# A two-layer transformer block on eight cores: another ending for layer 1's attention, a moved low-rank branch, and matmuls that only occupy TensorE

## The chip, the cores and the metric

The kernel runs on the eight NeuronCores of one Trainium2 chip. Each core runs the same program on its own inputs and nothing is exchanged between cores. The metric is the device time in microseconds of the slowest of the eight cores. Below, "records" are what the profiler writes for one instruction: a float32 matmul of 512 columns leaves two matmul records, a matmul with operands in the packed formats fp32r or bf16 leaves one.

## The reference

Two layers are applied to x of shape (2, 1024, 512). The part that this change touches is layer 1. With xn the layer norm of x:

```python
x = x + L1_attn(xn) + L1_ffn(xn)

# L1_attn: 32 query heads of 16, 8 key/value heads, rotary embedding, causal mask
scores = einsum('bqhd,bkhd->bhqk', xq, xk) / sqrt(16)        # -inf above the diagonal
out = einsum('bhqk,bkhd->bqhd', softmax(scores), xv).reshape(b, s, 512)
return out @ Wo

# L1_ffn: a dense product, a bias, and a routed low-rank branch (8 experts of rank 16, top 2)
base = x @ W_base.T + b_base
w    = top-2 weights of softmax(x @ W_router.T), renormalised
lora = einsum('ter,eor,te->to', einsum('td,erd->ter', x, lora_A), lora_B, w) * 2
return base + lora
```

## The kernel before, in words

**Tiling.** A core owns one batch's 1024 tokens in an order of its own and returns 256 of them (`OWN`, two blocks of 128, `OT = 2`). Layer 0 and layer 1's projections run first. In layer 1 the eight key/value groups are taken in four pairs (`PAIRS`); the two groups of a pair lie in partitions 0 to 63 and 64 to 127, so their score matmuls use one half of TensorE's rows each.

**The items.** Before a pair's softmax, the largest score of every query is found: `ITEMS1` is a list of 16 "row" items for a pair (a score matmul for all keys of 128 queries, line 1601, then a masked maximum on VectorE, line 1259), and then one "turn" (a transpose, line 1594, and two VectorE operations that make minus the maximum in two parts, lines 1099 and 1101). SyncE then copies the maxima into the pair's query slot with four DMAs (line 661), and the pair's first score tile waits for these DMAs. Row items write bank 4 when small and bank 5 and 6 when large (early ones also 2 and 3), so a row's matmul waits until VectorE has read the last row in the same bank.

**The ahead stretch.** The first 23 items (`AHEAD1`) run before any softmax tile. TensorE takes them between the last two of the eight matmuls of the dense product (`base`, line 1504). In the same stretch VectorE first makes the router's weights (lines 1215 to 1239, the "gate"), and behind the 23 items TensorE transposes the weighted low-rank activations (line 1679), ScalarE copies them, and TensorE multiplies them by lora_B into the banks of the dense product (line 1682). VectorE adds the two banks to the residual (line 1281).

**The tile loop.** 96 tiles (`TILES1`, 24 for a pair) follow, each a score matmul (line 1618, on the diagonal a second one with the mask, line 1621), an exponential on ScalarE (line 1001) and, one key block behind, the product with the values (line 1636). The remaining 45 items are spread over the first 64 tiles by `items1_behind`. Everything on an engine runs in program order; there is no scheduler. When a pair is done, ScalarE copies its heads out of bank 7 (line 994), and nine DMAs move them: one takes the sums of the softmax, eight take the heads into the layout of the output product (lines 668 and 675). VectorE inverts the sums (line 1267), TensorE spreads them over partitions (`sums1`, line 1651), VectorE multiplies (line 1272), and TensorE multiplies by Wo (`output1`, line 1660). For pairs 0 to 2 this lies in the later part of the loop (`NORM1_AT`, `OUT1_AT`), for the last pair behind it. Two additions (line 1295) and two DMAs (line 701) end the kernel.

Of the kernel before, what the change touches and what calls it, by code (L numbers as in the profile page):

```python
# [5 lines left out]
ALU = mybir.AluOpType  # L6
# [8 lines left out]
P = 128  # L15
# [11 lines left out]
HG = 4  # L27
# [182 lines left out]
def build(nc, x, wq0, bq0, wk0, bk0, wv0, bv0, wo0, bo0, wgu, wdn, wq1, wk1, wv1, wo1,  # L210
          wbase, bbase, wrt, la, lb, rcos, rsin, qmask, kmask, out):
    ctx = ExitStack()
    with ctx:
# [200 lines left out]
        inv1 = inv[:, 0, :]  # L414

# [71 lines left out]
        def _(sp):  # L487
# [168 lines left out]
            def max_rows1(p):  # L656
                sp.wait_ge(item1_done, TURN1_AT[p] + 1)
                for e in range(2):
# [5 lines left out]
            def store_o1(p):  # L664
# [5 lines left out]
                for e in range(2):  # L670
                    for h in range(HG):
                        r = HALF * e + DH * h
                        if p == PAIRS - 1 and e:
                            continue
                        sp.dma_start(oT1[r:r + DH, p, :], o_sb[p % 2][32 * h:32 * h + DH, e * OWN:(e + 1) * OWN]).then_inc(o_out1[p % 2], 16)
# [22 lines left out]
            store_o1(PAIRS - 1)  # L698
            for o in range(OT):
# [121 lines left out]
        def _(act):  # L821
# [163 lines left out]
            for o in range(OT):  # L985
                act.wait_ge(hwT_ready, o + 1)
                act.activation(hwT[:, o, :], bank(3)[:, 0:P], ACT.Copy).then_inc(hwT_done, 1)
# [8 lines left out]
            for at, (p, kt, c, e) in enumerate(TILES1):  # L996
# [5 lines left out]
                if at % PAIR_TILES == 1 and p:  # L1002
                    copy_o1(p - 1)
            copy_o1(PAIRS - 1)
            act.wait_ge(o1_copied, PAIRS)
            for h in range(HG):
                r = HALF + DH * h
                act.dma_start(oT1[r:r + DH, PAIRS - 1, :],
                              o_sb[(PAIRS - 1) % 2][32 * h:32 * h + DH, OWN:2 * OWN]).then_inc(o_out1[(PAIRS - 1) % 2], 16)

        @block.vector
        def _(dve):
# [205 lines left out]
            for o in range(OT):  # L1218
                chained(dve.max_index(topi[:, o, :], top[:, o, :], lg[:, o, :]))
            wait_chain()  # L1220
            chained(dve.tensor_copy(topf, topi[:, :, 0:2]))
            dve.wait_ge(gap_done, 2)
            chained(dve.tensor_scalar(esum, egap, 1.0, None, ALU.add))
            wait_chain()
            chained(dve.reciprocal(winv, esum))
            wait_chain()
            chained(dve.tensor_scalar(wt1, winv, 2.0, None, ALU.mult))
            wait_chain()
            chained(dve.tensor_tensor(wt2, wt1, egap, ALU.mult))
            wait_chain()  # L1230
            for o in range(OT):
                chained(dve.tensor_scalar(gate1[:, o, :], iota8[:, :], topf[:, o, 0:1], wt1[:, o:o + 1], ALU.is_equal, ALU.mult))
                chained(dve.tensor_scalar(gate2[:, o, :], iota8[:, :], topf[:, o, 1:2], wt2[:, o:o + 1], ALU.is_equal, ALU.mult))
            wait_chain()
            chained(dve.tensor_tensor(gates, gate1, gate2, ALU.add))
            wait_chain()
            for o in range(OT):
                g = gates[:, o, :].rearrange("p (e o) -> p e o", o=1).to_broadcast([P, E, R])
                dve.tensor_tensor(hw[:, o, :].rearrange("p (e r) -> p e r", e=E),
                                  hl[:, o, 0:E * R].rearrange("p (e r) -> p e r", e=E), g, ALU.mult).then_inc(hw_done, 1)  # L1240

# [48 lines left out]
            invert1(KC - 1)  # L1290
            normalise1(KC - 1)
# [6 lines left out]
        def _(pe):  # L1298
# [201 lines left out]

            def base(i):

                o, k = divmod(i, KC)
                pe.matmul(bank(o), own_tile(k, o), w_base[k], start=k == 0, stop=False)
# [253 lines left out]
```

## Time and profile before

| What | Value |
|---|---|
| Time before, median of 3 runs | 813.83 us (807.87 to 813.89) |
| The profiled execution's own time | 821.44 us |
| Its span (slowest core, core 5) | 819.6 us |
| Spans of the eight cores | 798.7 to 819.6 us |
| TensorE busy | 762.9 us, 93% of the span |
| VectorE, ScalarE, GpSimdE busy | 62%, 50%, 17% |
| The chain that ended last | 85% TensorE, 5% ScalarE, 4% VectorE |

A busy TensorE is not one at its peak: matmuls are pipelined, and each record includes its way through the array. The granted clock (PEclk) is the share of TensorE's full 2.4 GHz that it was given; 0.50 is 1.2 GHz. Layer 1's ahead stretch begins at about 708 us on core 5, the tile loop at 732 us, and the loop's last value product ends at 804.9 us.

### The profile page before, as it was taken

Reading aid. Unit: us, or ns where it says so; the run is one execution under the profiler, and the core shown is the slowest. Engines: PE = TensorE matmul, PEld = TensorE weight load, DVE = VectorE, ACT = ScalarE, POOL = GpSimd, SP = SyncE. Lnnn points to the kernel's source line nnn. Section 1 sums busy time; section 2 is a strip of 40 time slices with the busy share of each in tenths; the row PEclk is TensorE's granted clock in tenths of the full one; section 3 lists DMA queues with packets and bytes.
Section 4 is the critical chain, followed back from the end, with each engine's and each line's share of the span. In section 5 each row is a group of like instructions: output and inputs, shape, how many; then the busy total and the mean of one; then the engine's idle time right before and its main releaser. Section 6 shows DMA issues by size and latency. Waiting matters only on the chain.

```text
span 819.6 us, 10986 instructions; the slowest of 8 cores (798.7 to 819.6 us)
## 1 busy us (share of the span) xinstructions
PE 762.9 (93%) x4162; PEld 429.1 (52%) x4162; DVE 511.3 (62%) x673; ACT 408.4 (50%) x775; POOL 142.2 (17%) x119
## 2 busy tenths in 40 slices
PE   3999999999999999999999999999998989888895
PEld 2778777767777534333333334444433465535542
DVE  5422365465456688888888887756865027867631
ACT  3442212212221388777777777755767632126551
POOL 2253333223435302000000100100001011120000
PEclk9888888889999999999999999999999979869897
DMA  8469644555432250000000000000000041730000
GB/s 223 123 165 197 133 112 108 119 125 130 104 78 52 56 156 8 8 9 8 8 9 8 8 9 8 8 2 9 7 8 3 7 134 53 160 59 9 9 9 34
DMA packets 52340, 50.78 MB, mean 62 GB/s; under 512 B 9760, under 2 KB 36960, under 8 KB 52288
## 3 DMA queue, kind: packets, MB, share of 16 engines
q1 hardware_dynamic: 52160, 50.01, 24.9%
q8 instruction: 33, 0.54, 0.3%
q14 instruction: 19, 0.16, 0.1%
q10 hardware_dynamic: 128, 0.07, 0.0%
HBM read 39.47 MB, written 6.95 MB: 57 GB/s over the span
## 4 chain that ended last, share of the span: by engine, by line
PE 85%; ACT 5%; DVE 4%; issue 3%; DMA 1%; SPq 1%; POOL 0%; ACTq 0%; DVEq 0%
PE ps L1547 15%; PE ps L1476 14%; PE ps L1407 12%; PE ps L1301 11%; PE ps L1302 10%; PE ps L1303 10%; ACT buffer L951 3%; PE ps L1636 2%; PE ps L1618 2%; PE ps L1601 2%; PE ps L1363 1%; PE ps L1660 1%; PE ps L1523 1%; DVE buffer L1110 1%; PE ps L1312 1%
## 5 line engine op out<-in xcount | busy, mean ns | idle before, releaser
L1110 DVE TENSOR_REDUCE buffer<-ps 128x1 f32<-128x1024 f32 x256 | 303.3, 1219 | 93.2 <-PE ps L1407 92.2
L951 ACT ACTIVATE buffer<-ps 128x512 f32<-128x512 f32 x512 | 268.5, 601 | 107.6 <-PE ps L1476 107.5
L1476 PE MATMUL ps<-buffer 64*128 64x512 f32 x512 | 168.3, 470 | 10.5 <-ACT buffer L951 10.3
L1407 PE MATMUL ps<-buffer 64*128 64x512 f32 x512 | 163.2, 426 | 2.4 <-DVE buffer L1110 2.4
L724 POOL TENSOR_TENSOR buffer<-buffer 128x512 fp32r<-128x512 f32 (+5 forms) x58 | 103.1, 1793 | 314.5 <-ACT buffer L835 140.3
L1476 PEld LDWEIGHTS ps<-buffer 64*128 64x128 f32 x512 | 67.8, 184 | 158.6 <-ACT buffer L951 138.4
L1301 PE MATMUL ps<-buffer 128*128 128x512 f32 (+2 forms) x336 | 144.0, 429 | 3.0 <-POOL buffer L724 1.5
L1302 PE MATMUL ps<-buffer 128*128 128x512 f32 (+2 forms) x336 | 139.0, 414 | 0.0
L1303 PE MATMUL ps<-buffer 128*128 128x512 f32 (+2 forms) x336 | 138.6, 412 | 0.0
L1547 PE MATMUL ps<-buffer 128*17 128x512 f32 x1024 | 135.6, 601 | 1.0 <-ACT buffer L951 0.7
L1407 PEld LDWEIGHTS ps<-buffer 64*128 64x128 f32 x512 | 83.1, 187 | 30.5 <-issue 12.9
L1301 PEld LDWEIGHTS ps<-buffer 128*128 128x128 f32 (+2 forms) x336 | 67.0, 199 | 32.8 <-issue 14.5
L1303 PEld LDWEIGHTS ps<-buffer 128*128 128x128 f32 (+2 forms) x336 | 67.3, 200 | 15.8
L1302 PEld LDWEIGHTS ps<-buffer 128*128 128x128 f32 (+2 forms) x336 | 67.4, 200 | 13.3
L896 ACT ACTIVATE buffer<-ps 128x512 f32<-128x512 f32 (+1 forms) x22 | 13.1, 597 | 117.4 <-PE ps L1303 117.4
L1259 DVE CUSTOM_DVE_ANT_0 buffer<-ps,buffer 128x640 f32<-128x640 f32 (+3 forms) x64 | 46.2, 755 | 17.4 <-PE ps L1601 17.0
L1001 ACT ACTIVATE buffer<-ps 128x512 f32<-128x512 f32 (+3 forms) x96 | 40.9, 498 | 28.9 <-PE ps L1621 26.1
L1146 DVE TENSOR_TENSOR buffer<-buffer,ps 128x512 f32<-128x512 f32 (+1 forms) x22 | 15.1, 688 | 59.2 <-PE ps L1303 59.2
L835 ACT ACTIVATE buffer<-buffer 128x1024 fp32r<-128x1024 f32 (+1 forms) x22 | 22.9, 1040 | 55.3 <-DMA buffer<-in_wgu 55.3
L1601 PE MATMUL ps<-buffer 64*128 64x512 f32 (+3 forms) x96 | 33.7, 456 | 6.4 <-DVE buffer L1259 5.0
L1547 PEld LDWEIGHTS ps<-buffer 128*17 128x17 f32 x1024 | 17.1, 95 | 39.3 <-ACT buffer L951 20.2
L1618 PE MATMUL ps<-buffer 64*128 64x512 f32 (+3 forms) x96 | 28.1, 443 | 2.2 <-DMA buffer<-buffer 1.8
(128 smaller groups left out, 480.9 us busy)
## 6 DMA issues: line engine op xcount, KB each, us to landing
buffer<-in_wgu SPq DMA_DIRECT2D x40, 256.0 KB, 5.2
buffer<-qparts SPq DMA_DIRECT2D x72, 128.0 KB, 5.6
buffer<-in_wdn SPq DMA_DIRECT2D x20, 256.0 KB, 2.8
qparts<-buffer SPq DMA_DIRECT2D x16, 256.0 KB
buffer<-in_x SPq DMA_DIRECT2D x8, 256.0 KB, 5.3
buffer<-buffer SPq DMA_DIRECT2D x64, 32.0 KB
buffer<-kparts SPq DMA_DIRECT2D x12, 128.0 KB, 4.0
buffer<-buffer SPq DMA_DIRECT2D x80, 4.0 KB
```

The costliest lines, as they stand in the source:

```text
L724: pool.tensor_tensor(raw_lo, raw, hi.bitcast(F32), ALU.subtract).then_inc(done, 1)
L951: act.activation(prob[at % P_RING], bank(at % S_RING), ACT.Exp, scale=SCALE).then_inc(p_ready, 1)
L1110: dve.tensor_reduce(maxes[b % 2][:, h * TPC + a:h * TPC + a + 1], src, AX_X, ALU.max).then_inc(item_done, 1)
L1259: dve.tensor_tensor_reduce(out=masked[j % 2][:, 0:w], in0=src[:, 0:w], in1=q_mask2[:, N - w:N], scale=1.0, scalar=LOWEST, op0=ALU.add, op1 ...
L1301: pe.matmul(dst, hi_w, hi_x, start=start, stop=False)
L1302: pe.matmul(dst, hi_w, lo_x, start=False, stop=False)
L1303: return pe.matmul(dst, lo_w, hi_x, start=False, stop=stop)
L1407: last = pe.matmul(dst[:, k0:k0 + CH], q_slot[n][r:r + HALF, c, h % 2, a * P:(a + 1) * P].bitcast(F32R), k_max[r:r + HALF, k0:k0 + CH].bit ...
L1476: pe.matmul(bank(at % S_RING), k_slot[r:r + HALF, kt * P:(kt + 1) * P].bitcast(F32R), q_slot[n][r:r + HALF, c, h % 2, :].bitcast(F32R), st ...
L1547: mm = pe.matmul(bank(7)[32 * h:32 * h + DH + 1, :], v0[:, kt, :], prob[(HG * quad + h) % P_RING], start=(kt == 0), stop=(kt == TT - 1), t ...
L1601: last = pe.matmul(dst[:, k0:k1], q_slot1[p][r:r + HALF, t * P:(t + 1) * P].bitcast(F32R), k_slot1[p][r:r + HALF, k0:k1].bitcast(F32R), st ...
L1618: last = pe.matmul(dst[:, a:CH], k_slot1[p][r:r + HALF, kt * P:(kt + 1) * P].bitcast(F32R), q_slot1[p][r:r + HALF, cols].bitcast(F32R), st ...
```

## The change

Four things change in layer 1, all of them in the part after its projections.

1. **The last pair's ending.** Instead of going through DMAs, its heads are transposed by TensorE from ScalarE's copy (`turn_last`, four transposes into bank 2), so that each query lies in a partition. VectorE inverts the sums there and divides (`last_inv`, `last_o`), TensorE transposes back, and VectorE copies the result into the output product's operand. The product with Wo of the third pair, until now behind tile 95, is put between the two sets of transposes. The second of the two stores is issued by ScalarE.
2. **The low-rank branch.** It leaves the ahead stretch. The gate is put behind tile 12 of the loop on VectorE; the transposes come at tile 66 and the two products at tile 73, which start the accumulation in the output product's banks 5 and 6.
3. **106 matmuls whose results nobody reads** (`keep_clock`: 128 partitions, 128 x 512 columns in bf16, on a constant table): two behind each of the 23 items ahead (46), eight ahead of the first tile, one ahead of each of the 42 row items within the loop, and one behind each of the tiles 81 to 90 (10).
4. **Two of the first pair's four maximum DMAs** are issued by ScalarE, ahead of its first exponential.

```diff
+IDLE_AHEAD, IDLE_GAP, IDLE_ROW = 2, 8, 1
+IDLE_LAST = range(81, 91)
 NORM1_AT = {70: 0, 74: 1, 91: 2}
-OUT1_AT = {76: 0, 80: 1, 95: 2}
+OUT1_AT = {76: 0, 80: 1}
+GATES_AT = 12
+LORA_TURN_AT, LORA_AT = 66, 73
...
+            act.wait_ge(item1_done, TURN1_AT[0] + 1)
+            for s in range(MROWS):
+                r = HALF + ROWS + s
+                act.dma_start(q_slot1[0][r:r + 1, :].rearrange("o (t q) -> o t q", q=P),
+                              negm[0][NX1:2 * NX1, s, :].bitcast(F32)).then_inc(m_in1[0], 16)
...
             for at in range(len(TILES1)):
                 for j in items1_behind(at):
                     item1(j)
+                if at == GATES_AT:
+                    gate()
...
-            invert1(KC - 1)
-            normalise1(KC - 1)
...
+            dve.wait_ge(norm1_ready, KC)
+            chained(dve.reciprocal(last_inv, last_heads(bank(2))[:, :, DH]))
+            wait_chain()
+            for o in range(OT):
+                xs = slice(2 * HG * o, 2 * HG * (o + 1))
+                some = last_inv[:, xs].rearrange("q (x d) -> q x d", d=1).to_broadcast([P, 2 * HG, DH])
+                dve.tensor_tensor(last_o[:, o * P:(o + 1) * P].rearrange("q (x d) -> q x d", d=DH),
+                                  last_heads(bank(2))[:, xs, 0:DH], some, ALU.mult).then_inc(inv1_ready, 1)
+            for o in range(OT):
+                dve.wait_ge(norm1_ready, KC + o + 1)
+                dve.tensor_copy(oT1[:, KC - 1, o * P:(o + 1) * P], bank(o)[:, 0:P]).then_inc(on1_ready, 1)
...
+            def keep_clock(dst, n):
+
+                table = sel[:, :, :].rearrange("p a q -> p (a q)").bitcast(BF16)
+                for _ in range(n):
+                    pe.matmul(dst, table[:, 0:P], table[:, 0:CH], start=True, stop=True)
...
+                    if j >= AHEAD1:
+                        keep_clock(dst[:, 0:CH], IDLE_ROW)
...
+            def turn_last():
+                pe.wait_ge(o1_copied, PAIRS)
+                pe.wait_ge(p1_ready, len(TILES1))
+                for o in range(OT):
+                    for e in range(2):
+                        last = pe.transpose(bank(2)[:, (2 * o + e) * P:(2 * o + e + 1) * P],
+                                            o_sb[(PAIRS - 1) % 2][:, e * OWN + o * P:e * OWN + (o + 1) * P], ident[:, :])
+                last.then_inc(norm1_ready, 1)
+                output1(KC - 2)
+                for o in range(OT):
+                    pe.wait_ge(inv1_ready, KC + o)
+                    pe.transpose(bank(o)[:, 0:P], last_o[:, o * P:(o + 1) * P], ident[:, :]).then_inc(norm1_ready, 1)
...
                     item1(ahead)
+                    keep_clock(bank(7), IDLE_AHEAD)
...
+            keep_clock(bank(7), IDLE_GAP)
             for at in range(len(TILES1)):
                 scores1(at)
+                if at == LORA_TURN_AT:
+                    turn_lora()
+                if at == LORA_AT:
+                    lora()
...
+                if at in IDLE_LAST:
+                    keep_clock(bank(4), 1)
```

**The end of the ahead stretch on TensorE.** The rows are the program's TensorE instructions in order, with the semaphores that each waits for. L1594 is the first turn, L1601 the row items, L1679 and L1682 the low-rank branch, L1618 and L1621 the first tile. Before:

```order
L1594 MATMUL ps<-buffer 16x128 [waits item1_done]
L1601 MATMUL ps<-buffer 128x512 [waits item1_done]
L1601 MATMUL ps<-buffer 128x128
L1601 MATMUL ps<-buffer 128x128 [waits item1_done]
L1601 MATMUL ps<-buffer 128x512 [waits item1_done]
L1601 MATMUL ps<-buffer 128x256
L1601 MATMUL ps<-buffer 128x256 [waits item1_done]
L1679 MATMUL ps<-buffer 128x128 [waits hw_done,item1_done,pj_done]
L1679 MATMUL ps<-buffer 128x128 [waits hwT_done,hw_done]
L1682 MATMUL ps<-buffer 128x512 [waits hwT_done] x2
L1618 MATMUL ps<-buffer 128x512 [waits mask2,tables1,m_in1_0]
L1621 MATMUL ps<-buffer 128x128
```

And now, from the row item behind the turn (L1629 are the row items, L1523 the added matmuls, L1646 the first tile):

```order
L1523 MATMUL ps<-buffer 128x512 x2
L1629 MATMUL ps<-buffer 128x128 [waits item1_done]
L1523 MATMUL ps<-buffer 128x512 x2
L1629 MATMUL ps<-buffer 128x512 [waits item1_done]
L1629 MATMUL ps<-buffer 128x256
L1523 MATMUL ps<-buffer 128x512 x2
L1629 MATMUL ps<-buffer 128x256 [waits item1_done]
L1523 MATMUL ps<-buffer 128x512 x2
L1523 MATMUL ps<-buffer 128x512 [waits item1_done,pj_done]
L1523 MATMUL ps<-buffer 128x512 x7
L1646 MATMUL ps<-buffer 128x512 [waits mask2,tables1,m_in1_0]
```

The transposes, the copy and the products of the low-rank branch are gone from between the last row item and the first tile, and ten added matmuls stand there.

**The loop on VectorE around tile 12.** L1263 with a width is a row item's maximum, the 128x1 behind it reads it out, L1240 and L1244 are the last operations of the gate, L1103 and L1105 the second turn. Before, the gate (ending with L1235 and L1239) stood ahead of the very first row item (L1259):

```order
L1233 TENSOR_SCALAR buffer<-buffer 128x8
L1235 TENSOR_TENSOR buffer<-buffer 128x16 [waits dve_chain]
L1239 TENSOR_TENSOR buffer<-buffer 128x128 [waits dve_chain]
L1239 TENSOR_TENSOR buffer<-buffer 128x128
L1259 ISA buffer<-ps,buffer 128x640 [waits mask2,item1_ready]
```

And now:

```order
L1240 TENSOR_TENSOR buffer<-buffer 128x16 [waits dve_chain]
L1244 TENSOR_TENSOR buffer<-buffer 128x128 [waits dve_chain]
L1244 TENSOR_TENSOR buffer<-buffer 128x128
L1263 ISA buffer<-ps,buffer 128x512 [waits item1_done,item1_ready]
L1263 ISA buffer 128x1
L1263 ISA buffer<-ps,buffer 128x640 [waits item1_done,item1_ready]
L1263 ISA buffer 128x1
L1263 ISA buffer<-ps,buffer 128x128 [waits item1_done,item1_ready]
L1263 ISA buffer 128x1
L1103 TENSOR_SCALAR buffer<-ps 16x128 [waits m_in0_1,item1_ready]
L1105 SCALAR_TENSOR_TENSOR buffer<-ps,buffer 16x128 [waits negm1_hi]
```

Behind the gate stand the last row of the second pair, two rows of the third, and the second pair's turn.

**The end on TensorE.** Before (L1636 are value products, L1651 `sums1`, L1660 `output1`):

```order
L1660 MATMUL ps<-buffer 128x512 [waits on1_ready]
L1660 MATMUL ps<-buffer 128x512
L1636 MATMUL ps<-buffer 17x96 [waits p1_ready]
L1636 MATMUL ps<-buffer 17x96 x7
L1636 MATMUL ps<-buffer 17x64 [waits p1_ready]
L1636 MATMUL ps<-buffer 17x64 x7
L1636 MATMUL ps<-buffer 17x32 [waits p1_ready]
L1636 MATMUL ps<-buffer 17x32 x7
L1651 MATMUL ps<-buffer 128x128 [waits tables1,on1_ready,inv1_ready]
L1651 MATMUL ps<-buffer 128x128
L1660 MATMUL ps<-buffer 128x512 [waits on1_ready]
L1660 MATMUL ps<-buffer 128x512
```

And now (L1664 are value products, L1700 and L1706 the two sets of transposes, L1716 `output1`):

```order
L1664 MATMUL ps<-buffer 17x32 [waits p1_ready]
L1664 MATMUL ps<-buffer 17x32 x7
L1700 MATMUL ps<-buffer 128x128 [waits p1_ready,o1_copied]
L1700 MATMUL ps<-buffer 128x128 x3
L1716 MATMUL ps<-buffer 128x512 [waits on1_ready]
L1716 MATMUL ps<-buffer 128x512
L1706 MATMUL ps<-buffer 128x128 [waits inv1_ready] x2
L1716 MATMUL ps<-buffer 128x512 [waits on1_ready] x2
```

The wait for inverted sums that came by DMA has become waits for ScalarE's copy and for VectorE, and the third pair's output product stands between the transposes.

## Rows read from the trace of the kernel before

**Rows 1.** Spans and mean granted clock of two cores.
```profile
core 1: 812.1 us, clock 0.959
...
core 5: 819.6 us, clock 0.931
```

**Rows 2.** Stretches of core 5: its first 200 us, ahead, four pairs, end.
```profile
core 5: us, PE busy (x) PEld busy (x) DVE busy (x) ACT busy (x) POOL busy (x), PEclk, DMA share, GB/s
0.00:200.00 200.00, 185.90 (x703) 139.78 (x703) 95.77 (x123) 54.37 (x82) 70.91 (x56) 0.85 0.60 143
...
708.20:732.10 23.90, 19.38 (x43) 9.42 (x42) 17.68 (x53) 0.56 (x2) 5.25 (x5) 0.58 0.55 110
732.10:749.50 17.40, 14.53 (x161) 8.42 (x160) 12.63 (x33) 10.15 (x24) 4.59 (x4) 0.99 0.12 16
749.50:767.40 17.90, 15.41 (x193) 8.83 (x193) 12.38 (x34) 10.72 (x25) 0.00 (x0) 1.00 0.04 11
767.40:786.70 19.30, 17.61 (x191) 10.07 (x191) 10.77 (x27) 10.86 (x25) 0.00 (x0) 0.82 0.03 9
786.70:804.90 18.20, 18.19 (x224) 9.64 (x220) 2.48 (x4) 10.64 (x25) 0.00 (x0) 1.00 0.04 9
804.90:819.60 14.70, 5.00 (x8) 2.10 (x8) 2.75 (x4) 0.60 (x1) 0.00 (x0) 0.59 0.13 46
```

**Rows 3.** Core 0, columns as in Rows 2: the third pair.
```profile
748.95:765.90 16.95, 14.81 (x191) 8.61 (x191) 10.77 (x27) 10.53 (x25) 0.00 (x0) 1.00 0.04 10
```

**Rows 4.** Core 1 alike: pairs three and four, sum over the loop.
```profile
754.10:775.60 21.50, 19.48 (x189) 11.04 (x189) 11.26 (x27) 10.76 (x25) 0.00 (x0) 0.71 0.03 8
775.60:797.30 21.70, 21.70 (x224) 11.23 (x220) 1.99 (x4) 10.65 (x25) 0.00 (x0) 0.82 0.03 8
sum 80.50, PE 72.75 PEld 40.76 DVE 38.35 ACT 42.51 POOL 4.57; mean PE 18.19 PEld 10.19 DVE 9.59 ACT 10.63 POOL 1.14
```

**Rows 5.** Core 5, timeline: transposes in layer 1, then the end.
```profile
682.09 1.11 PE L1495 MATMUL ps<-buffer 128*128 128x128 f32 x8 [1.00 <-DVE buffer L1058]
...
802.11 1.98 PE L1660 MATMUL ps<-buffer 128*128 128x512 f32 x4
...
805.02 0.60 ACT L994 ACTIVATE buffer<-ps 128x512 f32<-128x512 f32 x1 [2.37 <-PE ps L1636]
...
809.90 0.95 DVE L1267 RECIPROCAL buffer<-buffer 32x128 f32<-32x128 f32 x1 [9.22 <-DMA buffer<-buffer]
...
812.64 3.78 PE L1660 MATMUL ps<-buffer 128*128 128x512 f32 x4 [0.51 <-DVE buffer L1272]
...
816.46 0.69 DVE L1295 TENSOR_TENSOR buffer<-buffer,ps 128x512 f32<-128x512 f32 x1 [1.02 <-PE ps L1660]
```

**Rows 6.** Core 5, timeline (start, length, engine): gate, DMAs, low-rank products.
```profile
706.19 0.17 DVE L1223 TENSOR_SCALAR buffer<-buffer 128x2 f32<-128x2 f32 x1 [3.02 <-ACT buffer L984]
...
708.83 1.34 DVE L1239 TENSOR_TENSOR buffer<-buffer 128x128 f32<-128x128 f32 x2
...
725.36 2.74 SPq L661 DMA_DIRECT2D buffer<-buffer  x4
...
728.56 3.62 PE L1682 MATMUL ps<-buffer 128*128 128x512 f32 x4
```

**Rows 7.** Core 5, timeline: full-array matmuls of 512 fp32r columns.
```profile
674.41 0.39 PE L1301 MATMUL ps<-buffer 128*128 128x512 f32 x1
674.64 0.39 PE L1302 MATMUL ps<-buffer 128*128 128x512 f32 x1
```

**Rows 8.** Core 5, groups by line: VectorE in the ahead stretch.
```profile
L1259 DVE CUSTOM_DVE_ANT_0 buffer<-ps,buffer 128x640 f32<-128x640 f32 (+7 forms) x22 | 14.6, 712 | 3.0 <-PE ps L1601 2.9
```

**Rows 9.** Core 5, chain of waits: the second pair's maximum DMAs.
```profile
747.70 1.78 DMA buffer<-buffer
```

**Rows 10.** Core 5, waits of TensorE in the second pair: total, times, longest.
```profile
PE ps L1618 <- DMA buffer<-buffer: 1.8, 2, 1.0
PE ps L1601 <- DVE buffer L1259: 0.9, 1, 0.9
```

More of the change, by code:

```diff
@@ L657, in max_rows1 @@
                 sp.wait_ge(item1_done, TURN1_AT[p] + 1)
-                for e in range(2):
+                for e in range(2 if p else 1):
                     for s in range(MROWS):
@@ L697, in _ @@
                     store_o1(at // PAIR_TILES - 1)
-            store_o1(PAIRS - 1)
-            for o in range(OT):
+            for o in range(OT - 1):
                 sp.wait_ge(res_ready, o + 1)
@@ L1003, in _ @@
                     copy_o1(p - 1)
+                if at == LORA_TURN_AT + 2:
+                    act.wait_ge(hwT_ready, 1)
+                    act.activation(hwT, bank(4)[:, 0:OT * P].rearrange("p (t f) -> p t f", t=OT), ACT.Copy).then_inc(hwT_done, 1)
             copy_o1(PAIRS - 1)
[L1005 to L1009, printed above, removed]
+            act.wait_ge(res_ready, OT)
+            act.dma_start(out[(OT - 1) * P:OT * P, :], res[:, OT - 1, :]).then_inc(out_stored, 16)
         @block.vector
@@ L1217, in _ @@
             dve.tensor_tensor(gap, top[:, :, 1], top[:, :, 0], ALU.subtract).then_inc(gap_done, 1)
[L1218 to L1234, printed above, removed]
@@ L1499, in own_tile @@
                 return x_own[:, k, o * P:(o + 1) * P]
+            def keep_clock(dst, n):
+                table = sel[:, :, :].rearrange("p a q -> p (a q)").bitcast(BF16)
+                for _ in range(n):
+                    pe.matmul(dst, table[:, 0:P], table[:, 0:CH], start=True, stop=True)
             def base(i):
                 o, k = divmod(i, KC)
-                pe.matmul(bank(o), own_tile(k, o), w_base[k], start=k == 0, stop=False)
+                last = pe.matmul(bank(o), own_tile(k, o), w_base[k], start=k == 0, stop=k == KC - 1)
+                if k == KC - 1:
+                    last.then_inc(base_done, 1)
             def project1(i):
@@ L1653, in sums1, with turn_lora, lora @@
                 mm.then_inc(norm1_ready, 1)
+            def turn_lora():
+                pe.wait_ge(item1_done, len(ITEMS1))
+                pe.wait_ge(hw_done, OT)
+                for o in range(OT):
+                    last = pe.transpose(bank(4)[:, o * P:(o + 1) * P], hw[:, o, :], ident[:, :])
+                last.then_inc(hwT_ready, 1)
+            def lora():
+                pe.wait_ge(hwT_done, 1)
+                for o in range(OT):
+                    pe.matmul(bank(5 + o), hwT[:, o, :], w_lb, start=True, stop=False)
+            def turn_last():
+                pe.wait_ge(o1_copied, PAIRS)
+                pe.wait_ge(p1_ready, len(TILES1))
+                for o in range(OT):
+                    for e in range(2):
[3 more added lines that the diff above has]
+                output1(KC - 2)
+                for o in range(OT):
+                    pe.wait_ge(inv1_ready, KC + o)
+                    pe.transpose(bank(o)[:, 0:P], last_o[:, o * P:(o + 1) * P], ident[:, :]).then_inc(norm1_ready, 1)
             def output1(k):
-                pe.wait_ge(on1_ready, k + 1)
+                if k < KC - 1:
+                    pe.wait_ge(on1_ready, k + 1)
                 if k == 0:
@@ L1659, in output1 @@
                 for o in range(OT):
-                    mm = pe.matmul(bank(5 + o), oT1[:, k, o * P:(o + 1) * P], w_o1[k], start=k == 0, stop=k == KC - 1)
+                    if k == KC - 1:
+                        pe.wait_ge(on1_ready, KC + o)
+                    mm = pe.matmul(bank(5 + o), oT1[:, k, o * P:(o + 1) * P], w_o1[k], start=False, stop=k == KC - 1)
                     if k == KC - 1:
@@ L1666, in _ @@
                 base(i)
+            pe.wait_ge(pj_done, len(PJ))
             ahead = 0
@@ L1695, in _ @@
                     values1(p, kt)
-            sums1(KC - 1)
+            turn_last()
             output1(KC - 1)
```

46 lines of the change are left out of this document (26 added, 20 removed).

## The prediction

> **What bounds the kernel now.** I read the cores first, then stretches, then the timeline. The slowest core is core 5 [rows 1], and the profiled execution took 821.44 us against its span of 819.6, so 1.8 us lie around a span. The median of the runs shown is 813.83, 7.6 lower: core 5 spent its first 200 us at a mean clock of 0.85 [rows 2], work that this change does not touch. Core 1 has 812.1, and with 1.8 around it 813.9, the median. So I make the sum for core 5, whose rows are the clearest, and for core 1, which stands for the median.
>
> Layer 1 has three stretches to look at. Ahead: 23.9 us at a clock of 0.58, with VectorE busy for 17.7 [rows 2]. The loop: on core 5 pairs of 17.4, 17.9, 19.3 and 18.2 us, 72.8 in all; the third, at 0.82 clock [rows 2], takes 16.95 where the clock is whole [rows 3]. A loop at whole clock is thus 17.4 + 17.9 + 16.95 + 18.2 = 70.45. Core 1 needs 80.5, with 21.5 and 21.7 in pairs at clocks of 0.71 and 0.82 [rows 4]. The end: 14.7 us, of which TensorE works 5.0, at 0.59 [rows 2].
>
> **Part 1, the last pair's ending.** ScalarE's copy ends at 805.6, VectorE gets the sums only at 809.9, behind the DMAs, and the last output product takes 3.78 us where the one at 802.1, the same four records, took 1.98 [rows 5]: TensorE had stood idle and fell to half clock. From the copy to the end of the span are 14.0 us. Now: four transposes, 1.11 (the eight records at 682.1 [rows 5]); the third pair's output product, 1.98, covers VectorE's inversion and division (if that took over 2 us, the difference would show); two transposes, half of 1.11; a copy of 128 columns, some 0.3 by its size; the last product 1.98, at whole clock because TensorE no longer stands idle for more than a copy; the addition 0.69; and the store as before, 2.5 (819.65 less the addition's end at 817.15). With 0.2 for hand-overs, 9.3: **4.7 less**. The bound below is 3, if these products still run at half clock. ScalarE's store and the DMAs that go away touch no other queue's work. The third pair's product leaves the loop: 1.98 less there.
>
> The transposes of this ending deserve a second look, as they would decide the clock. In layer 1's projections eight records take 1.11, 0.14 each [rows 5], with no sign of half clock. The Trainium skill, page "TensorE: Matmul & The Clock Gate", Part 4, says that transposes do not count as TensorE being busy, so that full clock does not come with them; by that rule the products behind them would run at 1.2 GHz, and the sum would be the rival D below. The row alone does not refute it, since other matmuls ran around it.
>
> **Part 2, the ahead stretch.** The two low-rank products, 3.62 us [rows 6], leave the path to the first tile; ten added matmuls stand there, two behind the last row and eight behind these. No bf16 matmul of 512 columns is in the trace; the nearest is one of 512 fp32r columns, which start 0.23 us apart [rows 7] at whole clock. I take 0.23, and 0.46 at half clock, as the output product doubles. Ten are 2.3. With transposes and copy gone too, about 2.4 us are won. VectorE stood 2.9 of its time in this stretch waiting for row matmuls [rows 8] at half clock; half of it, 1.5, goes if the clock stays up. Does it? The 46 added matmuls are 10.6 us at whole clock, beside VectorE's 14.6 for 22 maxima [rows 8], so TensorE is busy nearly throughout and does not slow VectorE much. The first turn's four DMAs took SyncE 2.74 [rows 6]; with two on ScalarE, which has nothing to do there, they land 1.4 earlier, beside the added matmuls, and SyncE's loads behind them move up, which nobody waits for. Sum: **4.0 less**, between 6 (added matmuls hidden behind the DMAs) and 13.5 more (half clock, priced under C).
>
> **Part 3, the loop.** First pair: nine rows stand ahead of the gate, 2.1 us of added matmuls, of which 0.8 fall into waits (TensorE is busy for 14.5 of 17.4 [rows 2]). The gate ran from 706.2 to 710.2, 4.0 us behind ScalarE's exponential [rows 6], beside GpSimd's work. Now the second pair's last row, two rows of the third and the turn queue behind it on VectorE, then the DMAs that the second pair's first tile waits for, 1.78 behind the last issue [rows 9]. TensorE already waits up to 1.0 for them [rows 10], so VectorE has no slack to hide it: I take 2.5, between 1 and 4. Pair: 21.2. Second pair: 13 rows lie ahead of the turn, 3.0 us; TensorE's waits there for VectorE (0.9) [rows 10] and ScalarE take some 0.8. Rows behind the turn fall into the wait for DMAs. Pair: 20.1. Third: eleven rows, 2.5, less 0.5, and 0.55 for the low-rank transposes, on 16.95: 19.5. There `sums1` now waits for the copy of these transposes as well, two exponentials behind; TensorE has tiles to spare, so I cost it at nothing (a microsecond if not). Fourth: less 1.98 for the output product, plus the same four records for the low-rank products, plus ten added matmuls, 2.3, of which half fall into waits for exponentials: 19.4. The loop: **80.2 on any core**, between 73 (all hidden) and 85 (none hidden, gate 4.0), if added matmuls keep the clock whole.
>
> **Sum.** Core 5: 72.8 to 80.2 is 7.4 more, less 8.7: 1.3 less. Core 1: 80.5 to 80.2, less 8.7: 9.0 less, a span of 803.1, and with 1.8 around it **804.9**. That is my forecast: unlucky cores are brought to what lucky ones pay.
>
> **The rivals.**
>
> A, the added matmuls lie wholly in waits and weight loads, and the gate finds VectorE idle (it is busy for 12.6 of 17.4 [rows 2]). For it: TensorE's matmuls include their way through the array, so a busy one is not full. Against it: nothing in the fourth pair is idle, 18.19 of 18.20 [rows 2]. Loop 73: 7.2 less than forecast, 797.7.
>
> B, the slowest core's lost time lies outside layer 1, as on core 5 [rows 2], and its loop had little half clock. Then only 1.3 is won: 812.5.
>
> C, slower. Half clock persists through the ahead stretch and the first pair despite the added matmuls, which then cost twice. TensorE would have 46 x 0.46 = 21.2 us of them, the rows' 11,776 columns at 0.46 for 512 are 10.6, and a dense product is 1.9; the stretch is then TensorE's, and with 3.7 for the eight 37.4 instead of 23.9: 13.5 more where I have 4.0 less. In the first pair 15 added matmuls cost 0.23 more each, and half clock itself 2.4, as on core 5's third pair: 5.9. Together 23.4, **828**. It decides from the point where TensorE's share of the stretch exceeds VectorE's 17.7. Against it: at half clock a stretch full of matmuls is just where the clock rose before, at the low-rank products ahead of the pair at 0.99 [rows 2].
>
> D, the change does not do what it says at the end: transposes leave TensorE at half clock, and two output products (2 x 1.8) and the transposes (0.8) cost 4.4 more: 809.3.
>
> **How the numbers follow.** Chances: forecast 0.45, A 0.22, B 0.16, D 0.09, C 0.08. The forecast's own spread, 799 to 810, comes from how much of the added matmuls is hidden. About 1%, 8.1 us, is what a measurement can tell: faster is under 805.7. The forecast gives 0.29 of its 0.45 there, A all 0.22, D 0.01: 0.52. Slower is C and the outer edge of B, 0.09. The rest, 0.39, is within. The range of 794 to 816 takes in A to B and leaves out C and the far ends of A and B.
>
> **What would show it.** In the trace after: a clock of 0.9 or more in the ahead stretch, and 19 to 21 us from the first row item to the first tile; cores whose loops agree within 3 us, at about 80; the second pair's turn some 2.5 us later after tile 12, behind the gate; 9 to 10 us from the last value product to the end, output products of about 2 us. I am wrong if loops are near 73 (A) or still spread by 8, if the ahead stretch is longer than 24, or if the third pair's output product ends later than VectorE's division.

## The result and the profile after

The changed kernel takes 861.31 us in the median of five runs, the kernel before 813.83: a ratio of 1.061, with an interval of 1.053 to 1.069. The forecast was 804.9, with a range of 794 to 816. Runs in which one die (four of the eight cores) took over 1% longer than the other at a lower clock, or that were over 1.5% above the fastest of the same kernel, are left out of every ratio, here and below.

Spans and mean granted clock of three cores, as in [rows 1]; then, from the page of core 2, the busy tenths of TensorE and its granted clock in 40 slices:

```profile
core 0: 822.9 us, clock 0.987
core 1: 850.5 us, clock 0.944
core 2: 859.4 us, clock 0.930
```
```profile
PE   4999999999999999999999999999889899899997
...
PEclk9999999999999999999999999999998969755569
```

In slices 36 to 38 (752 to 816 us) TensorE is busy for nine tenths or more and yet has half of its clock. By stretches of core 1, with the columns of [rows 2]: ahead, the four pairs, the end.

```profile
689.70:715.40 25.70, 24.73 (x93) 9.14 (x92) 17.02 (x48) 0.00 (x0) 5.18 (x5) 1.00 0.49 100
715.40:741.10 25.70, 23.34 (x177) 11.36 (x176) 14.23 (x47) 10.91 (x24) 4.58 (x4) 0.87 0.09 14
741.10:780.00 38.90, 38.85 (x214) 17.30 (x210) 12.77 (x35) 11.73 (x25) 0.00 (x0) 0.50 0.02 5
780.00:815.90 35.90, 35.02 (x206) 15.94 (x202) 11.89 (x29) 11.78 (x26) 0.00 (x0) 0.50 0.02 5
815.90:841.60 25.70, 25.70 (x234) 12.48 (x230) 2.01 (x4) 11.51 (x25) 0.00 (x0) 0.92 0.02 7
841.60:850.50 8.90, 4.60 (x17) 2.03 (x14) 2.61 (x7) 0.60 (x1) 0.00 (x0) 1.00 0.16 59
```

The second pair took 17.9 us at whole clock before [rows 2]; here it takes 38.9, with TensorE busy for 38.85 of it and the clock at 0.50. Six of the eight cores look like this: the clock falls between 731 and 741 us and stays at half for 85 to 89 us without a break, until the fourth pair has begun. Core 4 stands at 0.81 from 655 us on and falls to half for 3.4 and 10.2 us only. Core 0 keeps its clock until 782 us; its second pair shows what the added matmuls cost at whole clock, 23.8 us:

```profile
740.10:763.90 23.80, 22.88 (x214) 11.58 (x210) 12.56 (x35) 11.30 (x25) 0.00 (x0) 1.00 0.03 8
```

The slowest core after (core 2) is set against the one that stood for the median before (core 1). The ahead stretch takes 33.2 for 23.7, the loop 127.7 for 80.5, the time from the last value product to the end 8.8 for 14.8, and layer 1's rows start 3.4 earlier: 9.4 + 47.2 - 5.9 - 3.4 = 47.3, the whole difference of their spans. The ending gave what it should; the loop lost eight times as much.

**What one added matmul does.** TensorE on core 0 after, at whole clock (start, length, operation): L1629 are row items, L1646 scores, L1523 added matmuls.

```profile
749.60 0.39 PE L1646 MATMUL ps<-buffer 64*128 64x512 f32 x1
749.93 0.39 PE L1523 MATMUL ps<-buffer 128*128 128x512 bf16 x1
750.25 0.50 PE L1629 MATMUL ps<-buffer 64*128 64x512 f32 x1
750.25 0.50 PE L1646 MATMUL ps<-buffer 64*128 64x512 f32 x1
750.59 0.39 PE L1629 MATMUL ps<-buffer 64*128 64x512 f32 x1
750.91 0.39 PE L1523 MATMUL ps<-buffer 128*128 128x512 bf16 x1
751.23 0.49 PE L1629 MATMUL ps<-buffer 64*128 64x512 f32 x1
```

A row item and a score of 64 partitions each start together at 750.25: they use different halves of the array. The added matmul uses all 128. From its start to the next one's is 0.32 us, and from the start of a half-array matmul to the added one behind it 0.32 or 0.33, where the whole-array matmuls of [rows 7] stand 0.23 apart. In these rows no matmul starts on either half meanwhile.

### The profile page after: what moved, and what is told of

It is laid out like the page before. It is cut to its first block, busy times and chain, and to the rows that moved or that the text cites. A ratio compares the mean times of both kernels' runs of the same rounds, so it can differ in the third digit from the quotient of the medians.

```text
span 859.4 us, 11182 instructions; the slowest of 8 cores (822.9 to 859.4 us)
## 1 busy us (share of the span) xinstructions
PE 809.6 (94%) x4257; PEld 434.7 (51%) x4270; DVE 513.7 (60%) x676; ACT 411.1 (48%) x774; POOL 142.3 (17%) x119
## 4 chain that ended last, share of the span: by engine, by line
PE 84%; ACT 4%; DVE 4%; DMA 2%; issue 2%; SPq 2%; POOL 0%; ACTq 0%; DVEq 0%; POOLq 0%
PE ps L1573 14%; PE ps L1494 13%; PE ps L1425 11%; PE ps L1319 9%; PE ps L1320 8%; PE ps L1321 8%; PE ps L1629 5%; PE ps L1523 4%; PE ps L1664 3%; ACT buffer L953 3%; PE ps L1646 3%; PE ps L1381 1%; DVE buffer L1114 1%; DMA buffer<-in_wgu 1%; PE ps L1716 1%
## 5 line engine op out<-in xcount | busy, mean ns | idle before, releaser
L1319 PE MATMUL ps<-buffer 128*128 128x512 f32 (+2 forms) x336 | 136.6, 407 | 4.4 <-POOL buffer L726 2.6
L1320 PE MATMUL ps<-buffer 128*128 128x512 f32 (+2 forms) x336 | 131.6, 392 | 0.0
L1321 PE MATMUL ps<-buffer 128*128 128x512 f32 (+2 forms) x336 | 131.0, 390 | 0.0
L1005 ACT ACTIVATE buffer<-ps 128x512 f32<-128x512 f32 (+3 forms) x96 | 44.3, 491 | 104.4 <-PE ps L1649 95.8
L1263 DVE CUSTOM_DVE_ANT_0 buffer<-ps,buffer 128x640 f32<-128x640 f32 (+3 forms) x64 | 47.9, 757 | 74.4 <-PE ps L1629 74.1
L1319 PEld LDWEIGHTS ps<-buffer 128*128 128x128 f32 (+2 forms) x336 | 61.9, 184 | 33.6 <-issue 14.2
L1321 PEld LDWEIGHTS ps<-buffer 128*128 128x128 f32 (+2 forms) x336 | 62.0, 185 | 15.1
L1320 PEld LDWEIGHTS ps<-buffer 128*128 128x128 f32 (+2 forms) x336 | 62.1, 185 | 12.4
L1629 PE MATMUL ps<-buffer 64*128 64x512 f32 (+3 forms) x96 | 46.1, 541 | 5.1 <-issue 3.5
L1646 PE MATMUL ps<-buffer 64*128 64x512 f32 (+3 forms) x96 | 44.7, 559 | 0.5 <-issue 0.5
L1523 PE MATMUL ps<-buffer 128*128 128x512 bf16 x93 | 40.0, 486 | 2.3 <-DVE buffer L1263 2.0
```

The source lines that it names most:

```text
L1319: pe.matmul(dst, hi_w, hi_x, start=start, stop=False)
L1320: pe.matmul(dst, hi_w, lo_x, start=False, stop=False)
L1321: return pe.matmul(dst, lo_w, hi_x, start=False, stop=stop)
L1523: pe.matmul(dst, table[:, 0:P], table[:, 0:CH], start=True, stop=True)
L1629: last = pe.matmul(dst[:, k0:k1], q_slot1[p][r:r + HALF, t * P:(t + 1) * P].bitcast(F32R), k_slot1[p][r:r + HALF, k0:k1].bitcast(F32R), st ...
L1646: last = pe.matmul(dst[:, a:CH], k_slot1[p][r:r + HALF, kt * P:(kt + 1) * P].bitcast(F32R), q_slot1[p][r:r + HALF, cols].bitcast(F32R), st ...
```

## The experiments

Loops and pairs are given by core, since the slowest core often differs in other things: in half of the profiled runs, before and after included, two or four cores show a clock of 0.81 from about 655 to 675 us on.

**1. No added matmuls ahead of rows.**

```
-IDLE_AHEAD, IDLE_GAP, IDLE_ROW = 2, 8, 1
+IDLE_AHEAD, IDLE_GAP, IDLE_ROW = 2, 8, 0
```

> The changed kernel without the 42 added matmuls ahead of the row matmuls of the loop; those of the ahead stretch, of the gap and of the last pair stay. Theory 'rows' (each added matmul between half-array row matmuls costs TensorE 0.32 to 0.37 us at whole clock and 0.54 at half, which makes TensorE the bound of the loop, and the loop that is then dense on all cores is what the half clock of some 85 us goes with): the half clock after the first pair goes with them, the loop returns from 127 us to 73 to 80, and the time from 861.3 to 805 to 813. Rival 'ahead' (the 46 added matmuls ahead of the loop, on all cores at once, are what brings the half clock that begins at the end of the first pair): the half clock still begins near 735 us, the loop is 95 to 110 us, the time 830 to 848.

The profiled execution took 835.94. The long half clock is gone, but a shorter one still begins at 725 to 736 us on all eight cores, for 17 to 48 us; loops take 85 to 103. Neither theory holds as it was put. The time and the place of the fall are those of "ahead", the loops only in part, and the rows account for about half of the loss; but the next run has no added matmuls ahead, and on four of its cores the clock falls at that place all the same.

**2. No added matmul at all.**

```
+IDLE_AHEAD, IDLE_GAP, IDLE_ROW = 0, 0, 0
+IDLE_LAST = ()
```

> The changed kernel without any added matmul: the new ending, the moved low-rank branch and the moved gate alone. Both theories: the new ending gives 3 to 6 us, the first row item to the first tile falls from 23.9 by the 3.6 us of the low-rank products, the gate behind tile 12 gives back 1 to 4: 804 to 812 us, loops of 73 to 82. If the structure itself makes the loop slow, the time stays above 830.

824.52 us, a ratio of 1.008 [1.005, 1.011]: no faster, against both theories. The ahead stretch falls to 19.5 to 21.1 us as expected, the end to 8.8 to 9.8, but the half clock that began at 692 to 699 us goes on into the loop (first pair 25.8 on seven cores, where it was 17.4 [rows 2]) and on four cores it rises for 3.4 us and falls again behind the gate, at 726 to 729 us, for 23.9; loops of 87 to 99.

**3. Only the rows' added matmuls.**

```
+IDLE_AHEAD, IDLE_GAP, IDLE_ROW = 0, 0, 1
+IDLE_LAST = ()
```

> The changed kernel with the 42 added matmuls ahead of the loop's row matmuls and none of the others. Theory 'rows': the long half clock stays, loops of 115 to 128 us, 848 to 862 us. Rival 'ahead': no long half clock; 42 x 0.37 = 15.5 us on a loop of 73 to 76, 820 to 830 us.

855.47 us, 1.050 [1.041, 1.058], as theory "rows" has it. Core 0, ahead and the first three pairs:

```profile
690.90:712.30 21.40, 14.64 (x39) 7.73 (x38) 15.81 (x47) 0.00 (x0) 5.18 (x5) 0.61 0.53 110
712.30:747.30 35.00, 33.55 (x173) 15.44 (x176) 15.20 (x49) 11.00 (x24) 4.56 (x4) 0.50 0.07 17
747.30:786.20 38.90, 36.98 (x209) 17.31 (x209) 12.76 (x35) 11.71 (x25) 0.00 (x0) 0.50 0.02 5
786.20:822.20 36.00, 34.19 (x206) 16.03 (x204) 11.97 (x29) 11.78 (x26) 0.00 (x0) 0.50 0.02 5
```

The clock arrives low and never rises while rows run, 113 to 133 us on every core. With no added matmul (experiment 2) it was low for 27 to 82. The matmuls that were added in the loop do not lift the clock; they prolong its absence.

**4. Rows' added matmuls of 128 columns.**

```
-                        keep_clock(dst[:, 0:CH], IDLE_ROW)
+                        keep_clock(dst[:, 0:P], IDLE_ROW)
-                    pe.matmul(dst, table[:, 0:P], table[:, 0:CH], start=True, stop=True)
+                    pe.matmul(dst, table[:, 0:P], table[:, 0:dst.shape[-1]], start=True, stop=True)
```

> The changed kernel with the added matmuls ahead of rows cut from 512 to 128 columns; all else as in it. Theory 'columns' (the price is the time of the columns, 0.23 us for 512 at whole clock, so 0.06 now): 42 x 0.06 to 0.1 = 3 to 4 us on the loop, no long half clock, 808 to 820 us. Rival 'break' (a matmul over the whole array between row matmuls of half the array keeps these from overlapping and their weights from being loaded ahead, whatever its columns): 0.2 to 0.3 us each remain, 8 to 13 us, and the loop stays dense on TensorE: 825 to 855 us.

850.73 us, 1.042 [1.031, 1.052]. The second pair takes 34.04 us on all cores, at half clock; with 512 columns it takes 38.95, and with none 26.45 (experiments 1 and 2). For 16 added matmuls that is 0.78 us each with 512 columns and 0.47 with 128: the 0.31 between them is near the 0.35 that three quarters of the columns take at half clock (0.46 for 512, twice the spacing of [rows 7]), and the rest, some 0.4, is not columns. "Break" holds. The half clock lasts 78 to 96 us on all eight cores, with a quarter of the columns.

**5. The gate put back ahead of the row maxima,** all added matmuls kept.

```
+            gate()
             def item1(j):
                 ...
-                if at == GATES_AT:
-                    gate()
```

> The changed kernel with VectorE's gate put back ahead of the first row maximum; all added matmuls stay. Theory 'gate' (the gate behind tile 12 leaves TensorE waiting for row maxima late in the first pair, there the clock falls, and once fallen it does not come back while the loop runs): without it no half clock begins near 731 to 741 us, all cores run the loop as core 0 did, less 2 to 3 us for the gate, 92 to 96 us, and the time is 823 to 832. Rival 'dense' (the loop with the added matmuls falls to half clock by itself): loops of 115 to 127 us remain, 850 to 862 us.

Why the gate: on core 1 after, TensorE waits late in the first pair for the maxima that stand behind it on VectorE, and the clock falls at 734.

```profile
728.60 0.39 PE L1523 MATMUL ps<-buffer 128*128 128x512 bf16 x1 [0.45 <-DVE buffer L1263]
...
732.01 0.39 PE L1523 MATMUL ps<-buffer 128*128 128x512 bf16 x1 [1.26 <-DVE buffer L1263]
```

Core 0, which keeps its clock there, has the same two waits, 0.45 and 1.26 us. So they come ahead of the fall on six cores and do not force it.

With the gate back no core falls to half clock in the first two pairs. Cores 3 and 4 run the loop in 91.1 us at whole clock, cores 2 and 5 in 97 with one fall near 780; spans 816.7 to 826.2. Cores 0, 1, 6 and 7 began layer 1's rows 16 to 22 us later, stood at 0.81, and set this run's 855.65, above the 823 to 832 of "gate", with loops of 103 to 107; no half clock stands in their first two pairs either. Core 3, the four pairs:

```profile
716.90:738.50 21.60, 20.50 (x176) 10.27 (x175) 11.36 (x31) 10.78 (x24) 4.58 (x4) 1.00 0.10 17
738.50:762.30 23.80, 22.88 (x217) 11.56 (x209) 12.56 (x35) 11.32 (x26) 0.00 (x0) 1.00 0.03 8
762.30:784.10 21.80, 20.52 (x207) 10.56 (x202) 11.47 (x29) 11.32 (x26) 0.00 (x0) 1.00 0.03 9
784.10:808.00 23.90, 23.90 (x237) 11.83 (x230) 2.54 (x4) 11.51 (x25) 0.00 (x0) 1.00 0.03 7
```

TensorE has the same instructions here as in the change: cores 3 and 4 run them at whole clock throughout, six cores of the change at half clock from the first pair until the rows end.

**6. Gate back, added matmuls only ahead and in the gap.** As 5, with `IDLE_ROW = 0` and `IDLE_LAST` empty.

> The changed kernel with the gate back ahead of the first row maximum, and of the added matmuls only those of the ahead stretch and the gap; none in the loop or the last pair. Theory 'gate': the clock is whole when the loop begins and stays so; pairs of about 17.4 to 18, 17.9, 17 and 18.3, loops of 69 to 74; the ahead stretch stays at 25 us, the tail at 8.9: 803 to 810 us, 4 to 10 less than the kernel before. Rival 'half-array' (without full-array matmuls in the loop the clock falls again by itself at some tile and then stays low for 20 us or more): loops of 85 to 100 on several cores, 818 to 835 us.

The profiled execution took 813.50, another 823.99, against 811.99 to 818.36 of the kernel before: above the 803 to 810 of "gate", and no gain. The first pair is 17.3 us on six cores, but the clock falls in the second or third for 3 to 17 us, and loops take 76 to 82. On core 3 half clock came in the ahead stretch in spite of its added matmuls, and that took 33.2 us. From the pairs of 5 less those without added matmuls (17.3, 17.87, 17.45 and 18.26 at whole clock, here and in 1) come their prices: 4.3 us for 15, 5.9 for 16, 4.4 for 11, 5.6 for 10; 0.29, 0.37, 0.40 and 0.56 each.

**7. The kernel before with the new ending alone.** No added matmul, gate and low-rank branch where they were:

```
-            invert1(KC - 1)
-            normalise1(KC - 1)
+            ...                  # VectorE: L1295 to L1309 of the change
-            sums1(KC - 1)
+            turn_last()
             output1(KC - 1)
```

> The kernel before with only the new ending of the last pair (turned, divided and turned back by matmuls, the third pair's output product behind the first turns). The time from the last value product to the end falls from 14.6 to 14.85 us to 8.9, everything ahead of it is as before: 5 to 7 us less than the kernel before. If the long half clock comes from the ending, the loop would be slower too: 820 or more.

> The kernel before with only the new ending, timed again in more rounds: the fast runs 5 to 8 us under the kernel before (14.7 less 8.85 is 5.9 at the end; the third pair's output product, 1.9, moves from the loop into the ending), a ratio of 0.990 to 0.994.

In the first series a single run counts, 810.91 us against 811.99 to 818.36 of the kernel before, too few to tell. In the longer second series the ratio is 0.986 [0.980, 0.992]; the profiled execution took 803.17. It beats both kernels, by a little more than the 0.990 to 0.994 expected. Core 5, ahead, the four pairs and the end, against [rows 2]:

```profile
691.70:715.50 23.80, 19.35 (x43) 9.41 (x42) 16.96 (x52) 0.55 (x2) 5.34 (x5) 0.58 0.53 111
...
769.00:785.30 16.30, 16.30 (x220) 8.99 (x216) 2.48 (x4) 10.64 (x25) 0.00 (x0) 1.00 0.04 11
785.30:794.20 8.90, 4.60 (x18) 2.03 (x14) 2.60 (x7) 0.60 (x1) 0.00 (x0) 1.00 0.16 59
```

The fourth pair is 1.9 shorter, by the output product that left it, the end 5.8. Together that is 7.7 us, a ratio of 0.991, which lies inside the measured interval. The half clock of the ahead stretch lasts 20.5 us on all eight cores and is over within 2 us of the loop's start.

**8. Half-array added matmuls, gate back.** As 5, but each one ahead of a row uses only the row's 64 partitions, still 512 columns:

```
-                        keep_clock(dst[:, 0:CH], IDLE_ROW)
+                        pe.matmul(dst[:, 0:CH], table[r:r + HALF, 0:P], table[r:r + HALF, 0:CH], ..., tile_position=(r, 0))
```

> The changed kernel with the gate back as in the run before, and each added matmul ahead of a row confined to the half of the array that this row uses, 512 columns as before. Theory 'break' (the price is that a full-array matmul stands between matmuls of half the array, which then neither overlap nor load weights ahead): the second pair falls from 23.8 us at whole clock to 18 to 20.5. Rival 'columns': 0.3 us or more remain for each of its 16, 23 us or more.

A single run, 831.99, set by core 6, which began layer 1's rows some 20 us after most others; its first two pairs, at whole clock:

```profile
736.70:755.10 18.40, 15.57 (x176) 9.27 (x175) 11.76 (x31) 10.39 (x24) 4.58 (x4) 1.00 0.12 19
755.10:774.60 19.50, 17.33 (x210) 10.41 (x210) 12.73 (x36) 11.01 (x25) 0.00 (x0) 1.00 0.04 10
```

1.1 us for 15 and 1.6 for 16: 0.07 and 0.10 each, where the whole array cost 0.29 and 0.37 for the same columns. Three quarters of the price come from taking the whole array in place of the row's half: the columns then run beside nothing else, and the array goes from halves to whole and back. This pair of runs does not part the two; experiments 4 and 11 do, by the columns. The Trainium skill, page "TensorEngine Tiling (Array Packing)", section "Tiling Modes", says that changing the tiling mode, unlike changing the tile, drains the TensorE; by that rule a whole-array matmul among half-array ones costs more than its columns, and experiment 4 agrees, where a quarter of the columns left 0.47 us of 0.78.

**9. Gate back, no added matmul.** As 6, with `IDLE_AHEAD = IDLE_GAP = 0`.

> The changed kernel with the gate back and no added matmul: the low-rank branch still moved into the fourth pair and the new ending. Theory 'low-rank products' (ahead of the loop, at half clock, they were what lifted the clock in the kernel before; without them the half clock of the ahead stretch goes on into the loop, gate or no gate): the first pair takes 24 to 26 us at half clock on all cores, as in the run without added matmuls and with the moved gate (25.8), the half clock begun near 693 us lasts 30 us or more, loops of 80 to 95. Rival 'gate alone': the half clock ends by the loop's start as in the kernel before (20.5 us), first pair 17.4 to 20, loops of 70 to 75.

A single run, 818.89. The half clock of the ahead stretch lasts 27 to 31 us on seven cores instead of the 20.5 of experiment 7; the first pair takes 20.4 to 21.7 there, between the two theories' numbers. So with the low-rank products ahead of the loop the clock came back some 7 to 10 us earlier, worth 3 to 4 in the first pair, and the gate in the loop cost the other 4 to 5 of experiment 2 there. The two kernels also differ in a wait ahead of the stretch and in two DMAs, which no run takes apart.

**10. One added matmul behind each ahead item.** As 6, `IDLE_AHEAD = 1`.

> The changed kernel with the gate back, one added matmul instead of two behind each item of the ahead stretch, the eight of the gap kept, none in the loop or the last pair. Theory 'TensorE bounds the ahead stretch' (24.65 of 25.6 us busy; an added matmul there costs 0.26 us): 23 fewer take 4 to 6 us off, 19.5 to 21.5 us from the first row item to the first tile, if the clock stays whole; if the clock needs the second one, half clock and 24 us or more. Rival 'VectorE or the DMAs bound it': 24.5 to 25.7 as with two.

A single run, 817.65. The clock fell to half in the ahead stretch on all six cores that came to it at whole clock: 25.8 us with 10.2 at half on two, 32.5 to 33.8 with 27 to 31 at half on four. It needed the second one, and what one costs at whole clock can't be read. Core 7, at 0.81, fell too. But core 6, at 0.81, has no half clock in the stretch, nor has core 5 of the change, at 0.81 with two behind each item; first core 6, then that core 5, with the columns of [rows 2]:

```profile
692.50:715.20 22.70, 22.59 (x70) 9.30 (x69) 17.58 (x53) 0.00 (x0) 4.23 (x5) 0.81 0.48 95
```
```profile
690.10:718.60 28.50, 28.50 (x93) 10.09 (x92) 17.43 (x48) 0.00 (x0) 4.37 (x5) 0.81 0.43 86
```

5.8 us for 23 is 0.25 each at that clock, as theory "TensorE bounds the ahead stretch" has it.

**11. Gate back, whole array, 128 columns.** As 5 with the edit of 4.

> The changed kernel with the gate back, and the added matmuls ahead of rows over the whole array as in the change but with 128 columns instead of 512. At whole clock the second pair took 17.87 us with none of its 16 added matmuls, 23.78 with them (0.37 each) and 19.47 with them confined to half the array (0.10 each). Theory 'break' (what costs is that the array goes from halves to whole and back; 384 columns less save only 0.16 each): second pair 20.5 to 21.5 us. Rival 'columns' (a quarter of the columns, a quarter of 0.37): 19.0 to 19.6.

The second pair can't be read: the clock fell on all eight cores, at 717 to 754 us, with no gate in the loop. The first pair at whole clock takes 19.7 us, 0.16 for each added matmul, against 0.29 with 512 columns: 384 columns less save 0.13, where all of the price would be columns only if they saved 0.22. So some 0.12 of the 0.29 is not columns, and "break" stands there. But the gate is not the only thing that lets the clock fall.

**12 and 13. Which of the two.** The change with the edit of 8 alone, the gate where the change has it (12); the change with the gate later (13):

```
-GATES_AT = 12
+GATES_AT = 36
```

> The changed kernel, gate behind tile 12 as in it, with each added matmul ahead of a row confined to the half of the array that this row uses. Theory 'breaks keep it down': the clock falls at the gate near 726 to 735 us, but comes back after 14 to 48 us as without added matmuls; loops of 85 to 102 us. Rival 'the loop as such keeps it down' (any added matmul, broken or not): half clock of 80 us or more, second pairs of 28 us or more, loops of 110 to 125.

> The changed kernel with the gate behind tile 36, in the middle of the second pair, instead of tile 12; all added matmuls as in the change. Theory 'gate': the fall moves with it; on cores not limited otherwise the first pair is 21.7 us at whole clock, the half clock begins 12 to 20 us into the second pair and lasts until the rows end, loops of 105 to 118. Rival 'breaks alone': the half clock begins in or at the end of the first pair as in the changed kernel, loops of 120 to 129.

The profiled executions took 822.40 (12) and 842.96 us (13, where cores 0 and 1 stood at 0.81). In 12 the clock falls at 727 to 737 us on seven cores, at 719 on one, and comes back: after 3.4 us on three cores, after 27.3 at most on the rest; loops of 89 to 95. In 13 no core falls in the first pair. On cores 2 and 4 it falls at 757, behind the moved gate, on core 0 at 767; the other five don't fall in the second pair, and loops there take 92 to 104. Core 2, the four pairs:

```profile
715.90:737.50 21.60, 19.69 (x173) 10.27 (x175) 11.32 (x31) 10.75 (x24) 4.59 (x4) 1.00 0.09 17
737.50:766.50 29.00, 25.53 (x213) 13.20 (x209) 15.33 (x51) 11.46 (x26) 0.00 (x0) 0.84 0.03 7
766.50:802.50 36.00, 34.19 (x204) 15.97 (x202) 11.97 (x29) 11.79 (x26) 0.00 (x0) 0.50 0.02 5
802.50:829.00 26.50, 25.97 (x232) 12.70 (x230) 2.00 (x4) 11.51 (x25) 0.00 (x0) 0.89 0.03 7
```

So the fall, where there is one, moves with the gate, and the breaks decide how long it lasts: 85 to 89 us on six cores with whole-array added matmuls, 78 to 96 with whole-array ones of a quarter of the columns (experiment 4), 27 at most with half-array ones of all the columns (with none, 17 to 48, experiment 1). Where the gate falls behind tile 36, four cores at whole clock pass it with 25.1 us instead of 23.8, so its own price is 1.3; behind tile 12, core 0 of the change passes it with 23.0 instead of 21.6. Why one core falls and the next does not stays open, as does what the chip weighs.

## Why the prediction was wrong

**The price of an added matmul (Part 3)** is the step that failed first. I took 0.23 us, the spacing of whole-array matmuls among their like [rows 7], and let a part vanish in waits. Between half-array matmuls it is 0.29 to 0.56: 20.2 us for the 52 of the loop where I had some 7. The rows that would have warned show half-array matmuls starting in pairs in the loop before, here on core 5 (L1618 a score, L1601 a row item); a whole-array one splits such a pair.

```profile
763.85 0.38 PE L1618 MATMUL ps<-buffer 64*128 64x256 f32 x1
763.85 0.50 PE L1601 MATMUL ps<-buffer 64*128 64x512 f32 x1
```

**"If added matmuls keep the clock whole" (Part 3)** is the larger miss. From core 3 of experiment 5 (91.1) to core 1 of the change (126.2) are 35.1 us: 1.3 for the gate, 33.8 for half clock. I counted the gate as 2.5 us of VectorE's time and TensorE's wait for it as time alone, not as something behind which the clock can fall; and I took a busy TensorE for one whose clock stays. By the rows it does not: 38.85 of 38.90 us busy at 0.50. The Trainium skill, page "TensorE: Matmul & The Clock Gate", Part 1, has activity release the throttle; here a pair that the records show as wholly busy did not.

**Part 2, the ahead stretch.** The clock stayed whole there on five cores, as forecast, but the stretch took 24.8 to 25.7 us, not 19 to 21. TensorE is busy for 24.65 of 25.6 on core 0: 54 added matmuls at some 0.26 are 14 us, and even a row of 128 columns takes 0.26 us between two of them. I had set 10.6 us of added matmuls beside VectorE and let the rows lie under it; TensorE became the bound. Core 2 had 17.1 us of half clock here nonetheless, and 33.2; cores 4 and 5, at 0.81, took 28.5.

**Part 1, the ending.** Right in its mechanism, with terms that were too large: from the copy's end to the end of the span 8.1 us where I had 9.3, 5.9 less than before instead of 4.7. Core 2:

```profile
850.67 0.60 ACT L998 ACTIVATE buffer<-ps 128x512 f32<-128x512 f32 x1 [0.47 <-PE ps L1664]
...
851.32 0.65 PE L1700 MATMUL ps<-buffer 128*128 128x128 f32 x4 [0.75 <-ACT buffer L998]
...
851.81 1.88 PE L1716 MATMUL ps<-buffer 128*128 128x512 f32 x4
852.01 0.26 DVE L1300 RECIPROCAL buffer<-ps 128x16 f32<-128x16 f32 x1 [3.78 <-PE ps L1700]
...
853.53 0.38 PE L1706 MATMUL ps<-buffer 128*128 128x128 f32 x2
...
854.19 1.98 PE L1716 MATMUL ps<-buffer 128*128 128x512 f32 x4 [0.28 <-DVE buffer L1309]
```

The four transposes take 0.65 where I took 1.11: the eight records of [rows 5] are eight transposes, not four. The third pair's product covers VectorE, and both products are as short as the one at whole clock before [rows 5]. The clock is whole over all of the end (1.00 on core 1 above). Rival D thereby falls: by its rule they would have taken 3.8 each. My lower bound of 3 for this part put one product at half clock; with both, as in D, only some 1 would have been won.

**The rivals.** A fell with the price. B fell too: in it the loop takes the forecast's 80.2, and now it takes 96.9 or more on every core. C named half clock and the doubled price, at 0.08, and its sum of 828 is the nearest, but its place was wrong: the ahead stretch and the first pair mostly kept the clock, the second and third lost it, at 15 and 14 us each against 2.4 that I took from a pair with a short fall [rows 2]. **The sum** also set "unlucky cores are brought to what lucky ones pay": before, loops spread from 72.7 to 86.8, and after from 96.9 to 129.

## What to carry to other kernels

Price a filler matmul in the neighbourhood where it will stand: among half-array matmuls one over the whole array cost about four times what one over the same half did. A wait put on an engine that feeds TensorE costs its own time and, perhaps, the clock, and a loop that has lost the clock can run on at half of it for most of its length though the records show TensorE busy; so try edits of one kernel apart (here the ending alone won 1.4%, and the rest lost five times that).

## What the runs showed that I had not expected

The same loop has two ways to run that both last: three pairs with the same added matmuls took 67.2 us at whole clock (experiment 5, core 3) and 109.9 at half (experiment 3, core 0, with the gate in the loop). Whole-array added matmuls of 128 columns let the clock fall on all eight cores without any gate, those of 512 columns did not in the first two pairs. And added matmuls in the ahead stretch, meant to hold the clock, made it 33 us where they failed to (experiments 6 and 10), against 23.9 before [rows 2].
